# Last layer: where GpSimd copies the next batch's rows, and in which order VectorE folds the exponentials

### What is the reference?

```python
latn = _layernorm(latents, ln2_w, ln2_b)              # (8, 56, 128)
kv_input = jnp.concatenate([xn, latn], axis=1)        # (8, 1556, 128)
q = latn @ Wq
k, v = jnp.split(kv_input @ Wkv, 2, axis=-1)          # 16 heads of 64
weight = jnp.einsum('bhld,bhnd->bhln', q * scale, k * scale)
weight = jax.nn.softmax(weight, axis=-1)
out = jnp.einsum('bhln,bhnd->bhld', weight, v)
return out.transpose(0, 2, 1, 3).reshape(b, l, INNER) @ Wo
```

### What does the change do?

- GpSimd's copies for batch b wait for the spreading of the maxima of units 2b-3 (keys, queries) and 2b-1 (values), where they waited for the weighing of units 2b-4 and 2b-3. In GpSimd's queue the values of batch b and the keys and queries of batch b+1 now stand next to each other.
- VectorE's work on the sums of the exponentials is put in another order. Between the joined maximum and the turned maxima it folds four to two (1 instruction, 896 columns) instead of adding the last four chunks (1 instruction, 1792 columns). Behind the diagonal it adds the last four chunks two by two (2 instructions, 896 columns) and then folds two to one, where it folded four to two and two to one.
- Two semaphores become one, which counts to two.

```diff
@@ GpSimd
             def keys_queries(b, par):
                 if not isinstance(b, int):
-                    stand(pool, S("weighed3"), 2 * b - 3 + WEIGHED)
+                    stand(pool, S("max_spread3"), 2 * b - 2)
...
             def values(b, par):
                 if not isinstance(b, int):
-                    stand(pool, S("weighed3"), 2 * b - 2 + WEIGHED)
+                    stand(pool, S("max_spread3"), 2 * b)
...
             add_exponentials(0, 0)
-            add_exponentials(1, 1)
             with pool.Fori(1, NB // 2) as i:
                 for par in range(2):
                     b = 2 * i + par
                     keys_queries(b, par)
+                    add_exponentials(2 * b - 3, 1)
                     add_exponentials(2 * b - 2, 0)
                     values(b, par)
-                    add_exponentials(2 * b - 1, 1)
-            for u in (UNITS - 2, UNITS - 1):
+            for u in (UNITS - 3, UNITS - 2, UNITS - 1):
                 add_exponentials(u, u % 2)
@@ VectorE
-                def fold(cnt, u):
-
-                    stand(dve, S("all_added3"), u + 1)
-                    dve.wait_ge(chain, cnt.mark(dve.tensor_tensor(EA[:, 0:2, :], EA[:, 0:2, :], EA[:, 2:4, :], ALU.add)))
+                def halve(u):
+
+                    stand(dve, S("added3"), u + 1)
+                    dve.tensor_tensor(EA[:, 0:2, :], EA[:, 0:2, :], EA[:, 2:4, :], ALU.add).then_inc(S("halved3"), 1)
+
+                def fold(cnt, u, up):
+
+                    stand(dve, S("halved3"), u + 1)
+                    dve.wait_ge(chain, cnt.mark(dve.tensor_tensor(EA[:, 0:2, :], EA[:, 0:2, :], SU[0:CK, up, 8:10, :],
+                                                                  ALU.add)))
+                    dve.tensor_tensor(EA[:, 0:2, :], EA[:, 0:2, :], SU[0:CK, up, 10:12, :], ALU.add)\
+                       .then_inc(S("all_added3"), 1)
+                    stand(dve, S("all_added3"), u + 1)
                     dve.tensor_tensor(EA[:, 0, :], EA[:, 0, :], EA[:, 1, :], ALU.add).then_inc(S("joined3"), 1)
...
                     if not last:
                         join_max((s + 1) % 2, running)
-                    stand(dve, S("added3"), u + 1)
-                    dve.tensor_tensor(EA, EA, SU[0:CK, s % 2, 8:12, :], ALU.add).then_inc(S("all_added3"), 1)
+                    halve(u)
```

More of the change, by code:

```diff
@@ L566, in _ @@
                                     base=0, pattern=[[-1, 128]], channel_multiplier=1))
-            pool.nop().then_inc(S("ident_made"), 1)
+            pool.nop().then_inc(S("pool_made"), 1)
             link(pool.memset(pm[:, :], 1.0))
@@ L730, in _ @@
             top_queries(0, 1)
-            pool.memset(VN[:, :, :, 0:1], 1.0).then_inc(S("ones_made"), 1)
+            pool.memset(VN[:, :, :, 0:1], 1.0).then_inc(S("pool_made"), 1)
             for k in range(NT):
@@ L1371, in project_q @@
                 pe.wait_ge(S("q_ready"), layer + 1)
-            pe.wait_ge(S("ident_made"), 1)
+            pe.wait_ge(S("pool_made"), 1)
             pe.wait_ge(S("rows_clear"), 2)
@@ L1840, in top_act @@
                 right_out(0, 2)
-                act.wait_ge(S("ones_made"), 1)
+                act.wait_ge(S("pool_made"), 2)
                 values_in(0)
@@ L2188, in slot @@
                     if drain:
-                        fold(cnt, u - 1)
+                        fold(cnt, u - 1, (s - 1) % 2)
                         output(u - 2, i, 1, s % 2)
```

### What does the profiler show before the change?

The page is one execution under the profiler, slowest core; times in us unless marked ns, Lnnn a source line. Parts: engine busy times, 40 slices in busy tenths (PEclk is TensorE's granted clock), DMA queues, the critical chain, the costliest instruction groups (busy, mean ns, idle before and its releaser), DMA issues.

```text
span 1860.0 us, 30812 instructions
## 1 busy us (share of the span) xinstructions
PE 1677.5 (90%) x11456; PEld 987.6 (53%) x11456; DVE 1409.4 (76%) x2377; ACT 1024.4 (55%) x1502; POOL 692.9 (37%) x319
## 2 busy tenths in 40 slices
PE   5999999989999999589898899998879899999997
PEld 2666666656666658245454455454446344544453
DVE  3666676446565541699999999999964699898986
ACT  3555666556666663255555565565544655555542
POOL 2000023024323400277677677766621133333321
PEclk9999999999999999799999999999979999999999
DMA  4010016002221110202012021120110000000000
GB/s 110 34 51 35 34 37 155 21 34 68 78 72 52 63 39 1 68 8 73 15 59 71 2 73 38 35 73 1 56 53 31 1 34 33 34 34 26 30 12 5
DMA packets 24143, 81.46 MB, mean 44 GB/s; under 512 B 3717, under 2 KB 10934, under 8 KB 24000
## 3 DMA queue, kind: packets, MB, share of 16 engines
q1 hardware_dynamic: 20976, 71.94, 11.5%
q0 software_dynamic: 3024, 7.60, 1.6%
HBM read 60.86 MB, written 18.66 MB: 43 GB/s over the span
## 4 chain that ended last, share of the span: by engine, by line
PE 49%; DVE 25%; issue 16%; ACT 5%; POOL 4%; SPq 0%; DVEq 0%; DMA 0%; POOLq 0%; ACTq 0%
PE TR L898 9%; PE PS L882 7%; PE PS L1014 6%; DVE m L2263 5%; PE PO L916 4%; DVE VV L2267 4%; DVE ACC L2267 3%; PE PM L1050 3%; PE PO L1050 3%; PE PS L846 3%; DVE ACC L2113 2%; PE TR L1442 2%; DVE ST L1977 2%; POOL ST L721 2%; PE PS L841 2%
## 5 line engine op out<-in xcount | busy, mean ns | idle before, releaser
L721 POOL TENSOR_SCALAR ST<-ST,limit 128x1500 f32<-128x1500 f32 x54 | 219.7, 4068 | 179.0 <-DVE limit L2329 179.0
L898 PEld LDWEIGHTS TR<-ident,ST 112*125 112x125 f32 x1536 | 192.3, 190 | 61.5 <-issue 59.6
L898 PE MATMUL TR<-ident,ST 112*125 112x112 f32 x1536 | 221.5, 280 | 0.7 <-ACT ST L1585 0.7
L1585 ACT ACTIVATE ST<-TR 125x448 f32<-125x448 f32 x256 | 139.0, 544 | 151.1 <-PE TR L898 151.1
L810 PE MATMUL TR<-ones,ident 128*128 128x448 f32 x434 | 186.8, 564 | 28.1 <-DVE VV L2299 13.4
L2263 DVE MAX8 m<-VV 128x8 f32<-128x750 f32 x224 | 203.2, 929 | 0.0
L1576 ACT ACTIVATE ST<-ST,least_r 112x1500 f32<-112x1500 f32 x128 | 196.8, 1538 | 5.4 <-DVE least_r L1977 5.3
L593 POOL TENSOR_TENSOR QP<-ACC,hm 128x672 f32<-128x672 f32 x15 | 19.6, 1307 | 457.6 <-PE PS L882 346.2
L725 POOL TENSOR_TENSOR ST<-ST 128x1500 f32<-128x1500 f32 x54 | 181.9, 3368 | 15.1 <-POOL ST L721 15.1
L1664 ACT ACTIVATE ST<-PS 125x448 f32<-125x448 f32 (+1 forms) x208 | 112.5, 543 | 130.2 <-PE PS L1014 126.1
L1014 PE MATMUL PS<-QP,KTT 128*125 128x448 f32 (+1 forms) x416 | 171.8, 549 | 4.4 <-ACT ST L1664 3.6
(11 more groups left out here) (346 smaller groups left out, 3142.8 us busy)
## 6 DMA issues: line engine op xcount, KB each, us to landing
NAT<-in_ctx SPq DMA_DIRECT2D x20, 750.0 KB
CT<-ctx_transposed SPq DMA_DIRECT2D x12, 750.0 KB, 10.8
ctx_transposed<-CT SPq DMA_DIRECT2D x8, 750.0 KB, 4.1
ctx_normal<-NAT SPq DMA_DIRECT2D x8, 750.0 KB
NAT<-ctx_normal SPq DMA_DIRECT2D x8, 750.0 KB
ctx_transposed<-QB SPq DMA_DIRECT2D x8, 750.0 KB, 10.9
KTT<-ctx_transposed SPq DMA_DIRECT2D x8, 750.0 KB, 4.3
VV<-ctx_normal SPq DMA_DIRECT2D x8, 750.0 KB
```

The source lines that it names most:

```text
L721: pool.tensor_scalar(P[:, k % 2, :], SC[:, k % 2, :], limit[:, k % 2:k % 2 + 1], None, ALU.is_ge).then_inc(S("reached"), 1)
L898: mm = pe.transpose(TR[0:CK, (k + r) % 2, m * PAIR:(m + 1) * PAIR], RP[0:PAIR, k % RING, c * CK:(c + 1) * CK], ident[0:PAIR, 0:PAIR])
```

### What were the times without the change?

| what | value |
|---|---|
| time, median of 3 (lowest to highest) | 1861.52 us (1858.14 to 1861.53) |
| profiled execution: its own time, its span | 1861.68 us, 1860.0 us |
| granted TensorE clock, mean of the span | 0.976 |
| busy over the span: PE, DVE, ACT, POOL | 90%, 76%, 55%, 37% |
| 1700 to 1750 us: PE, DVE, ACT, POOL busy | 48.05, 47.28, 26.15, 14.78 us of 50 |
| 1700 to 1750 us: granted TensorE clock | 1.00 |

### What was expected?

TensorE was taken as busy for all but a piece of each 23.1 us slot. Copies +3.6 to +8.4 us, maxima about 2 us back, 16 slots at 0.1 adding 1.6: about +4, so 1865.5 us, range 1855 to 1871.

### Did it help?

The kernel needs nearly the same time, 0.25% more.

| | before | after |
|---|---|---|
| time, median of 7 | 1861.52 us (1857.04 to 1863.45) | 1865.78 us (1864.1 to 1868.56) |
| ratio to before, 95% interval | | 1.0025 [1.0016, 1.0035] |
| profiled execution: its time, its span | 1861.68, 1860.0 us | 1865.37, 1863.6 us |
| 1700 to 1750 us: PE, DVE, ACT, POOL busy | 48.05, 47.28, 26.15, 14.78 | 48.34, 47.27, 24.57, 13.86 |
| 1700 to 1750 us: granted clock | 1.00 | 1.00 |

The kernel became 0.25% slower. The clock is the full one in this stretch both times, so what differs there is the order of the work.

What follows compares the result with a forecast made beforehand.

Steps and rivals of the forecast that it cites:

- the mechanism the prediction named: GpSimd's copies, behind the spreading, run beside VectorE's added folds from SBUF ahead of the subtraction; 0.6 to 1.4 us per batch.
- 3.6 to 8.4 us for the copies: Cost of GpSimd's copies beside VectorE's added folds, over six batches: +3.6 to +8.4 us.
- about 2 us for the running maxima: Gain from copies no longer stretching VectorE's running maxima: about 2 us in all.
- 1.6 us for 16 slots at 0.1: Net loss of 0.1 us in each of 16 slots, from the later subtraction against the earlier diagonal: 1.6 us.
- about +4: Sum of all terms for the whole kernel: about +4 us, giving 1865.5 us.
- win 0.5 to 0.6 us by the earlier diagonal: Ordinary slot: a 1.08 us fold replaces the 2.02 us addition ahead of the diagonal, winning 0.5 to 0.6 us.
- lose 0.7 before chunk 7: Subtraction and ScalarE's chunk 4 copy 1.1 us later, slack some 0.35 us: new TensorE wait of about 0.7 us.
- 0.6 to 1.4 us on the copies in each of six batches: Delay per batch from GpSimd's copies running beside VectorE's folds ahead of the subtraction: 0.6 to 1.4 us.
- 0.7 us in one slot of four: Gain where copies no longer stretch two running maxima: 0.7 us in one slot of four; project slots have room.
- some 2.2: Time of two running maxima without the copies: some 2.2 us, against 3.58 us with them.
- ScalarE's copy of chunk 4: Holds TensorE's scoring of chunk 7: ends at 1732.79, weight load at about 1733.15, slack some 0.35 us.

### Why was the prediction right?

The forecast was 1865.5 us, 4 us slower than before, and 1865.78 was measured. The main cause of the loss is a collision that needs both parts of the change: GpSimd's copies of the next batch run beside VectorE's last addition ahead of the subtraction of the maxima, and there the new order has left no slack. That is the mechanism the prediction named, and it costs 5.08 us over 15 slots. That the forecast came within 0.3 us is luck, as the terms below show.

- The loss is not the sum of the parts: moving the copies alone gave 1858.77 us (ratio 0.999, a gain), the new fold order alone 1863.2 us (1.0013), both together 1865.78 us (1.0025). Moving only the copies 3.8 us later in the changed kernel, behind the first subtraction, brought 1861.38 us (1.0004) and took 5.08 us off the 15 slots.
- The sum itself: the prediction added 3.6 to 8.4 us for the copies, took off about 2 us for the running maxima and added 1.6 us for 16 slots at 0.1. That makes 3.2 to 8.0 us; "about +4" stands near its low end, and the prediction gives no reason for that. Measured in the slots were 5.08 us for the copies, 2.83 us back from the maxima, and 0.09 us in place of the 1.6 (the new order with the copies behind the subtraction against the old one, 355.40 for 355.31 us): 2.34 us. To these comes the end of the kernel with 1.59 us, which the prediction left out, and the start of the stage takes back 0.33. So 1.6 us that was not there stood in for 1.6 us that was forgotten.
- The prediction had an ordinary slot win 0.5 to 0.6 us by the earlier diagonal and lose 0.7 before chunk 7, which may be scored only when ScalarE has copied chunk 4. Both terms were right. From the first scores of a slot to the spreading TensorE took 2.25 us before and 1.59 after, 0.66 won. From chunk 4 to the weighing behind chunk 7 it took 3.01 us before and 3.65 after, 0.64 lost; the trace shows 0.38 us of it as the wait for ScalarE's copy. The ordinary slot went from 23.06 to 23.05 us. The 0.1 us that it put on every slot was too even: the project slot, where the old diagonal was less late, lost 0.28 us with the fold order changed alone, and the ordinary slots nothing.
- It put 0.6 to 1.4 us on the copies in each of six batches: right, 0.89 us in five of them and 0.63 in the first. The 0.63 us fold of two to one takes 1.52 us beside the copies, so the subtraction, the exponentials and the copy of chunk 4 are late by the same amount, and chunk 7 waits 1.28 instead of 0.38 us.
- It let about 2 us come back from the running maxima, 0.7 us in one slot of four. The 0.7 is right, but one slot of four is four slots, and they gave 2.8: with the copies moved alone the slots took 2.83 us less and the time fell by 2.3. The row was misread on the way: a pair of these maxima takes 2.88 us without the copies of keys and queries, not "some 2.2"; only 0.7 of the 3.58 us were theirs. Another addition of GpSimd's lies over the start of the pair in ordinary slots, but no run tests whether it makes the rest. The run with the copies moved alone also shows a mistake in how the terms were tied: the copies were charged as if their new place were bad in itself. In the old order they begin when 0.3 us of a fold is left, and then run beside the subtraction, which costs nothing. The place is bad only with one more addition behind the diagonal.
- Missing from the sum was the drain, the work behind the last slot. No next scores hide the later subtraction there: from the last reduction of maxima to the last fold the changed kernel takes 21.85 us, the one before 20.31, 1.5 us lost. What follows takes the same in both (19.84 and 19.79 us), so the growth of the end is the drain's. With the old order put back in the last two units the drain took 20.30, but the slot before it grew by 0.68. The first slot won 0.94 us, which was not foreseen either, and which is what holds the new order's 15 slots level against 0.28 us lost in each project slot.
- It took ScalarE's copy of chunk 4 for what would hold chunk 7, and so TensorE. The wait is there, but it isn't the only bound. When ScalarE copied chunk 4 ahead of the second part of the exponentials, the wait was gone and the time still 1864.62 us: VectorE then filled the ordinary slot by itself, 23.55 us, with its first maximum slowed from 1.13 to 1.89 us by GpSimd's later addition. It isn't settled what a slot would take with both gone.

What stays open: with VectorE's fold order changed alone the median rose by 2.2 us, its trace shows well under 1. That the new order is worth nothing in the slots (355.40 us for 355.31) rests on one trace of each kernel.

### What carries over to other kernels?

Before an instruction is moved ahead of or behind a critical hand-over, write down for both sides what it frees and what it delays: here 0.66 us won at the diagonal were paid back as 0.64 us at a bank that one copy frees, some 9 us later. Here a small copy on a helper engine had no cost of its own, it had the cost of its neighbour: the copies of keys and queries cost 0.7 us beside the running maxima; with the values' copy next to them they cost 0.9 us beside the last folds, and nothing beside a subtraction that reads PSUM. What two changes do alone does not add up to what they do together, so time them together too, and the drain at the end must be summed apart from the steady slots.

### What did the runs show of the hardware?

In these traces a GpSimd copy and a VectorE addition whose inputs are both in SBUF held each other up for most of an instruction. The values' copy of 56x128 elements took 0.28 us beside a subtraction with one input in PSUM, 0.48 us when the end of a fold stood before it, and 0.94 us beside an addition from SBUF; the 0.63 us fold took 1.52 us beside copies of 0.22 and 0.93 us. The subtraction was 3.94 us for two with the copies beside it and without. The Trainium skill, "SBUF — State Buffer", section "Who interferes with whom", says that a VectorE instruction with two SBUF inputs contends with a GpSimd instruction that reads SBUF, for a pair of ports that is locked and not shared out, and that one with at most one SBUF input, outside the modes that use two ports, does not contend; the traces agree, with these numbers.

A short wait in TensorE's row cost more than the trace shows as idle: with the wait of 0.38 us before chunk 7 the stretch from chunk 4 to the weighing was 0.64 us longer than without (3.65 for 3.01 us), with that of 1.28 us it was 1.54 us longer (4.55 us), so 0.26 us more both times. In both, the weight load of chunk 7 starts together with its matmul and not ahead of it.
